# VectorE's order in the prologue of a one-core transformer block, and more constant products on TensorE

## The chip, the core and the metric

The kernel runs on one core of a Trainium2 chip. The metric is the device time of one execution in microseconds (us); the time of a kernel is the median of its runs. A profiled execution gives the trace; its times are counted from the start of the span. TensorE does matrix products, ScalarE copies and functions, VectorE element-wise work and maxima, GpSimd some more of it, and SyncE issues most of the transfers. Each engine takes its own instructions in the order in which they are written, and waits on semaphores for the others.

## The reference, cut to what matters

For each of 4 sequences of 512 tokens with 256 channels, three layers add up:

```python
e = one_hot(idx, 256)                                  # tokens
layer_one = pos_embd @ e                               # pos_embd: lower triangular Toeplitz of v
h = tril((e @ Wq.T) @ (layer_one @ Wk.T).T) @ (e @ Wv.T) + 0.001
h = h + attention(layernorm(h), qkv_w, qkv_b, out_w, out_b)   # 16 heads of 16, softmax
h = h + ffn(layernorm(h), W1, b1, W2, b2, scale)       # 1024 hidden, exact gelu, plus a product of 16 tokens
```

## The kernel before

All products run in a reduced 32-bit format; to hold the precision, each operand is split into a high half (a rounded copy) and a low half (the rest), and a product is two or three passes over the halves. One engine makes the high half, another subtracts it from the original for the low half.

The program is one prologue, then the same code for each of the four sequences (`sequence(b, more)`), in which the work of sequence b overlaps the first layer and the first scores of sequence b + 1. Nothing is planned at run time: the order of work on each engine is the order in which the code of that engine (`block.tensor`, `block.vector` and so on) is written, and semaphores tie the engines. The change touches three spots.

**The head of the prologue.** SyncE issues the loads: the two token matrices, the token row `idx_row` (semaphore `idx_in`), a small list `idx_cols` (`cols_in`), then the weights. TensorE multiplies the two token matrices (L1006); ScalarE writes the high half `g_mat[0]` (L453), VectorE the low half `g_mat[1]` (L647). VectorE also makes the transposed one-hots (`one_hotT`, L622, from the token row), the copy of the column list (L630), the four one-hots (`one_hot`, L626, from that copy), and the low halves of the weights (`weight_low(n)`, L642): n = 0 is the Toeplitz matrix, 1 the value matrix, 2 the attention's input weights `wqkvT`, 3 its output weights `woT`. GpSimd makes the high halves of these four (L373) and counts `split_h`; VectorE counts each low half in `split_l`, those of `g_mat` first. On TensorE the query products (L1015) wait for both low halves of `g_mat` and the transposed one-hots, the mix products (L1021) for the one-hots and `split_l` of 4, the value products (L1037) come next, then the attention of the first layer (L997), whose diagonal blocks VectorE masks (L671). Small selectors (`selections()`) are made on VectorE too; TensorE waits for them and for `woT` just ahead of the first sequence.

**The last maxima of the prologue.** For the softmax, TensorE computes score blocks (`scores_for_max(b, ahead, n)`, L1121) into a few banks, and VectorE takes the maximum of each (`max_of(n)`, L740). MG = 16, FFN_MAX = 20, LEAD = 21: the prologue does blocks 0 to 20, and the sequence the other 43. Blocks 16 to 19 share two banks, block 20 has one: it waits until maximum 19 is done. After the maxima, VectorE takes the low halves of two more query and key tiles (`qk_low(2)` and `qk_low(3)`, L724), which the first steps of the sequence need. Between the blocks TensorE runs constant products (`keep_busy`, L1134), whose result nobody reads.

**The boundary of two sequences.** The output of sequence b is added up in two halves (`add_low`, L962, semaphore `out_made`); TensorE waits for them before it uses two banks again in the first score blocks of sequence b + 1 (`scoresT_block(s, i)`, L1194: step s, head i).

Of the kernel before, what the change touches and what calls it, by code (L numbers as in the profile page):

```python
# [19 lines left out]
NT = T // P  # L20
# [11 lines left out]
LEAD = FFN_MAX + 1  # L32
# [17 lines left out]
def tower_kernel(nc, A):  # L50
    ctx = ExitStack()
    with ctx:
        def sb(name, shape, dt=F32):
            return ctx.enter_context(nc.sbuf_tensor(name, shape, dt))

        def sem(name):
            return ctx.enter_context(nc.semaphore(name))
# [27 lines left out]
        idx_col_i = sb("idx_col_i", [P, (B + 1) * NT], I32)  # L85
        idx_col = sb("idx_col", [P, (B + 1) * NT])
# [39 lines left out]
        def f32(ap):  # L126
            return ap.bitcast(F32)

        def flat(t):
            v = t[:]  # L130
            return v if len(v.shape) == 2 else v.rearrange("p a b -> p (a b)")
# [67 lines left out]
        cols_in = sem("cols_in")  # L199
# [8 lines left out]
        idx_ready = sem("idx_ready")  # L208
# [19 lines left out]
        def seq_waits(eng, b, ahead=0):  # L228

            def wait(name, k):  # L230
                eng.wait_ge(S[name], b * COUNT[name] + (ahead * COUNT[name] + k))
            return wait
# [387 lines left out]
        def _(dve):  # L620
            def one_hotT(j):
                dve.tensor_scalar(onehotT[:, j, :], idx_row, row_id[:, j:j + 1], None, ALU.is_equal)\  # L622
                    .then_inc(S["hotT_made"], 1)

            def one_hot(i, seq):
                dve.tensor_scalar(onehot[:, i, :], iota_free[:, :], idx_col[:, seq * NT + i:seq * NT + i + 1], None,  # L626
                                  ALU.is_equal).then_inc(S["hot_made"], 1)

            dve.wait_ge(cols_in, 16)
            dve.tensor_copy(idx_col[:, :], idx_col_i[:, :]).then_inc(idx_ready, 1)  # L630
            dve.wait_ge(idx_in, 16)
            dve.wait_ge(consts, 8)
            dve.wait_ge(idx_ready, 1)
            for j in range(ND):
                one_hotT(j)
            for i in range(NT):
                one_hot(i, 0)

            def weight_low(n):
                dst, at, width, _ = SPLITS[n]  # L640
                dve.wait_ge(split_h, n + 1)
                dve.tensor_tensor(flat(dst[1]), wstage[:, at:at + width], f32(flat(dst[0])), ALU.subtract)\  # L642
                    .then_inc(split_l, 1)

            for j in range(ND):
                dve.wait_ge(g_split_h, j + 1)
                dve.tensor_tensor(g_mat[1][:, j, :], bank[j][:, 0:D], f32(g_mat[0][:, j, :]), ALU.subtract)\  # L647
                    .then_inc(split_l, 1)
            for n in range(3):
                weight_low(n)  # L650

            def selections():
                dve.wait_ge(sel_zeroed, 4)
                for g in (0, 32):
                    dve.tensor_copy(sel1[0][:, g:g + 4], ident[:, 1:9:2]).then_inc(sel_made, 1)
                    dve.tensor_copy(sel2[0][:, SHIFTS + g:SHIFTS + g + 4], ident[:, 9:17:2]).then_inc(sel_made, 1)
                dve.tensor_copy(sel1[1][:, 64:68], ident[:, 1:9:2]).then_inc(sel_made, 1)
                dve.tensor_copy(sel2[1][:, SHIFTS + 64:SHIFTS + 68], ident[:, 9:17:2]).then_inc(sel_made, 1)
                dve.reduce_max(token_of[:, :], ident[0:LR, 0:LR].rearrange("p (g i) -> p i g", i=4), axis=AX.X)\
                    .then_inc(sel_made, 1)  # L660

            def mix_low(wait, j, banks=MIX):
                wait("mix_h", j + 1)
                dve.tensor_tensor(mixT[1][:, j, :], bank[banks[j]], f32(mixT[0][:, j, :]), ALU.subtract)\
                    .then_inc(S["mix_l"], 1)


            def att_mask(wait, k, banks):
                wait("att_sum", k + 1)
                diag = bank[banks[k]][:, P * k:P * (k + 1)]  # L670
                dve.tensor_tensor(diag, diag, causal[:, :], ALU.mult).then_inc(S["att_masked"], 1)  # L671
# [49 lines left out]
            def qk_low(wait, n):  # L721
                f = (2, 0, 3, 1)[n]
                wait("qk_h", n + 1)
                dve.scalar_tensor_tensor(out=qk[1][:, n % 2, :], in0=bank[QK[n]],  # L724
                                         scalar=qk_bias[:, f:f + 1], in1=f32(qk[0][:, n % 2, :]),
                                         op0=ALU.add, op1=ALU.subtract).then_inc(S["qk_l"], 1)

            def values(wait, i):
                wait("v_sum", i // 2 + 1)
                dve.tensor_tensor(  # L730
                    v_ext[:, i, :, 0:HD],
                    bank[V[i // 2]][:, D * (i % 2):D * (i % 2 + 1)].rearrange("p (h d) -> p h d", d=HD),
                    v_bias[:, :].rearrange("p (h d) -> p h d", d=HD), ALU.add).then_inc(S["v_made"], 1)

            def max_of(wait, n, first=False):

                g = n // MG
                at = n % MG
                wait("scores", n + 1)
                dve.reduce_max(row_max[:, g % 2, at:at + 1], bank[max_bank(n, first)], axis=AX.X)\  # L740
                    .then_inc(S["reduced"], 1)
# [7 lines left out]
            first = seq_waits(dve, 0)  # L749
            for j in range(ND):  # L750
                mix_low(first, j, MIX_ZERO)
            weight_low(3)
            selections()
            att_mask(first, 0, ATT_FIRST)
            for k in range(1, NT):
                att_mask(first, k, ATT_FIRST)
# [24 lines left out]
                qk_low(first, n)  # L781
            for i in range(NT):
                values(first, i)
            for n in range(MG):
                max_of(first, n, True)
            mix_low(seq_waits(dve, 0, 1), 0, MIX_FIRST)
# [1 line left out]
            mix_low(seq_waits(dve, 0, 1), 1, MIX_FIRST)  # L788
            for n in range(MG, LEAD):
                max_of(first, n)  # L790
            for n in (2, 3):
                qk_low(first, n)

            def sequence(b, more):

# [194 lines left out]
        def _(pe):  # L990
# [72 lines left out]
            first, second = seq_waits(pe, 0), seq_waits(pe, 0, 1)  # L1063
# [67 lines left out]
            def keep_busy(n, count):  # L1131

                for _ in range(count):
                    pe.matmul(bank[n], toep[0][:, 0:P], toep[0][:, :], start=True, stop=True)  # L1134
# [22 lines left out]
            for n in range(MG):  # L1157
# [7 lines left out]
                    mix_part(second, j, part, MIX_FIRST)  # L1165
                else:
                    keep_busy(7, 1)
            keep_busy(7, 3)
            turn_max(first, 0)
            scores_for_max(0, 0, MG)  # L1170
            keep_busy(7, 2)
            first("max_l", 1)
            for n in range(MG + 1, LEAD):
                scores_for_max(0, 0, n)
                keep_busy(7, 1)
            second("mix_l", ND)
            pe.wait_ge(split_l, ND + len(SPLITS))
            pe.wait_ge(sel_made, 7)
# [2 lines left out]
            def sequence(b, more):  # L1181

                wait, wait_next, wait_last = (seq_waits(pe, b, ahead) for ahead in (0, 1, -1))
# [43 lines left out]
                def more_scores(count):  # L1227
                    for n in islice(left, count):
                        scores_for_max(b, 0, n)
# [32 lines left out]
                for s in range(STEPS):  # L1262
                    g, kb = s // NT, s % NT
                    for i in range(GH):
                        if more and s == 0 and i < 2:


                            wait_next("qg_made", i + 3)
                            if b:
                                wait_last("out_made", i + 1)  # L1270
                        if (s, i) == (0, 2):
                            wait("qk_l", 3)
                            if more:
                                wait_next("mix_l", 1)
                        if more and (s, i) == (1, 0):
                            wait_next("mix_l", ND)
                        if more and (s, i) == (ATT_STEP + 2, 3):
                            wait_next("att_l", 3)
                        scoresT_block(s, i)
                        if not more and s == 0 and i < 2:  # L1280

                            wait_last("out_made", i + 1)
                        if (s, i) == (0, 2):
                            wait("qk_l", 4)
                        if s == STACK:
                            more_scores((0, 0, 2, 2)[i])
                        else:
                            more_scores(2 if i == 3 and s < 3 else 1)
                        if s >= LAST and i == 2:
                            weigh_values(s - 1)  # L1290
                        between(s, i)
                    if kb == 1 and g >= 1:
                        turn_out(g - 1)
                    if 0 < s < LAST:
                        weigh_values(s - 1)
# [142 lines left out]
                for k in range(NH - AHEAD, NH):  # L1438
                    n = ONE_BANK + 2 * (k - NH + AHEAD)
# [44 lines left out]
                    wait_next("max_l", 1)  # L1484
                    scores_for_max(b, 1, FFN_MAX)
                if more and not later:
                    keep_busy(6, 6)
                if later:
                    wait_next("qk_l", 3)
                    mix_product(wait_later, 0)  # L1490
# [4 lines left out]
            for b in range(B - 1):  # L1495
                sequence(b, True)
# [44 lines left out]
```

## Time and profile before

| what | value |
|---|---|
| median of 3 runs | 488.8 us (487.69 to 489.52) |
| the profiled execution | 488.15 us, of which the span is 486.3 us |
| TensorE busy | 461.3 us, 95% of the span |
| VectorE busy | 331.9 us, 68% |
| ScalarE busy | 263.8 us, 54% |
| GpSimd busy | 70.7 us, 15% |
| granted TensorE clock, mean | 0.994 |

Busy shares are means over the whole span. What sets the end at a given place is read from the chain of waits, which follows the last instruction back through what released each step. The timelines give each engine's instructions with the idle time ahead of them and its releaser in brackets. The granted clock is on record only from some way into the execution; ahead of that, the spacing of equal products tells the level.

### The profile page before, as it was taken

What the parts mean: (1) busy time and instruction counts of PE and PEld (TensorE: products, weight loads), DVE (VectorE), ACT (ScalarE), POOL (GpSimd) and SP (SyncE); (2) the same over time, 40 slices, a digit from 0 to 9 for tenths busy, and PEclk for the clock granted to TensorE, in tenths of its full rate; (3) what the DMA queues carried; (4) which work ended last, traced back from release to release, by engine and by line L of the source; (5) the groups of instructions that cost most, each with busy time, mean ns of one, the idle gap of its engine ahead of it and who ended that gap; (6) DMA issues with size and microseconds to landing.
All of it is one profiled execution on the core that took longest, in us unless ns stands there. A gap on an engine that the chain in (4) does not pass through costs nothing.

```text
span 486.3 us, 7067 instructions
## 1 busy us (share of the span) xinstructions
PE 461.3 (95%) x2585; PEld 319.6 (66%) x2585; DVE 331.9 (68%) x719; ACT 263.8 (54%) x480; POOL 70.7 (15%) x96
## 2 busy tenths in 40 slices
PE   3989999999999999999999999999999999998995
PEld 2877645566878855566878855566878844535784
DVE  2574997745867987835867987835876898715524
ACT  5555257676353476676453476666453356784441
POOL 4117600001200421001200431001210020001200
PEclk9989999999999999999999999999999999999999
DMA  7808434000360084000260084000270054000001
GB/s 219 246 1 112 111 61 68 1 3 21 64 69 1 14 185 67 1 3 14 65 75 1 14 184 67 1 3 1 51 81 1 10 101 67 1 3 0 1 1 44
DMA packets 18786, 24.74 MB, mean 51 GB/s; under 512 B 5952, under 2 KB 10432, under 8 KB 18752
## 3 DMA queue, kind: packets, MB, share of 16 engines
q1 hardware_dynamic: 17504, 20.88, 23.6%
q0 software_dynamic: 960, 3.15, 2.8%
q8 instruction: 21, 0.34, 0.3%
q10 hardware_dynamic: 288, 0.26, 0.2%
q14 instruction: 13, 0.11, 0.1%
HBM read 8.81 MB, written 2.62 MB: 24 GB/s over the span
## 4 chain that ended last, share of the span: by engine, by line
PE 82%; DVE 9%; ACT 3%; DMA 2%; issue 1%; SPq 1%; DVEq 0%; POOL 0%; ACTq 0%
PE bank L1205 13%; PE bank L1194 13%; PE bank L1121 11%; PE bank L1397 10%; PE bank L1386 10%; PE bank L997 8%; DVE row_max L740 5%; PE bank L1102 4%; PE bank L1301 2%; PE bank L1021 2%; PE bank L1015 2%; PE bank L1221 1%; PE bank L1085 1%; DMA idx_col_i<-in_idx_cols_dram 1%; DMA q_stack<-qk_l 1%
## 5 line engine op out<-in xcount | busy, mean ns | idle before, releaser
L740 DVE TENSOR_REDUCE row_max<-bank 128x1 f32<-128x512 f32 x256 | 163.1, 684 | 42.5 <-PE bank L1121 41.4
L543 ACT ACTIVATE probs<-bank 128x512 f32<-128x512 f32 x256 | 138.3, 602 | 74.1 <-PE bank L1194 73.6
L1121 PE MATMUL bank<-k_stack,q_stack 80*128 80x512 f32 x256 | 106.1, 420 | 4.1 <-DVE row_max L740 1.7
L1194 PE MATMUL bank<-q_stack,k_stack 98*128 98x512 f32 x256 | 99.3, 426 | 0.5 <-ACT probs L543 0.2
L1194 PEld LDWEIGHTS bank<-q_stack,k_stack 98*128 98x128 f32 x256 | 45.5, 189 | 57.2 <-ACT probs L543 34.9
L1205 PE MATMUL bank<-probs,v_ext 128*32 128x512 f32 x512 | 68.2, 605 | 0.7 <-ACT probs L543 0.7
L1121 PEld LDWEIGHTS bank<-k_stack,q_stack 80*128 80x128 f32 x256 | 48.2, 189 | 28.6 <-DVE row_max L740 18.9
L1397 PE MATMUL bank<-w_h,hot 128*128 128x272 f32 x256 | 57.0, 289 | 0.0
L380 POOL TENSOR_TENSOR rstd<-var_eps,minus_half 128x2 f32<-128x2 f32 x16 | 11.6, 722 | 232.6 <-DVE var_eps L691 232.6
L1397 PEld LDWEIGHTS bank<-w_h,hot 128*128 128x128 f32 x256 | 43.6, 189 | 0.9 <-ACT hot L581 0.6
L1397 PE MATMUL bank<-w_l,hot 128*128 128x272 f32 x128 | 36.9, 288 | 0.0
L587 ACT ACTIVATE probs<-bank,b_col 128x512 f32<-128x512 f32 x32 | 21.8, 681 | 26.0 <-PE bank L1392 26.0
L581 ACT ACTIVATE hot<-probs 128x512 fp32r<-128x512 f32 x32 | 20.3, 635 | 21.1 <-PE bank L1397 20.6
L917 DVE TENSOR_TENSOR hot<-probs,hot 128x512 fp32r<-128x512 f32 x32 | 21.9, 684 | 12.6 <-PE bank L1397 11.5
L487 ACT ACTIVATE qk_h<-bank,qk_bias 128x512 fp32r<-128x512 f32 x16 | 10.9, 687 | 29.0 <-PE bank L1102 29.0
L1397 PEld LDWEIGHTS bank<-w_l,hot 128*128 128x128 f32 x128 | 24.3, 190 | 2.2
L1386 PE MATMUL bank<-xT_h,w_h 128*128 128x512 f32 x64 | 22.0, 419 | 2.6 <-ACT xT_h L481 1.4
L431 POOL TENSOR_TENSOR h<-h,b_row 128x256 f32<-128x256 f32 x16 | 11.8, 765 | 73.3 <-PE bank L1397 60.0
L1386 PE MATMUL bank<-xT_h,w_l 128*128 128x512 f32 x64 | 22.1, 396 | 0.0
L718 DVE TENSOR_TENSOR xT_l<-bank,xT_h 128x512 fp32r<-128x512 f32 (+1 forms) x20 | 11.3, 581 | 15.7 <-ACT xT_h L481 15.7
L1205 PEld LDWEIGHTS bank<-probs,v_ext 128*32 128x32 f32 x512 | 10.1, 108 | 17.6 <-issue 11.7
L417 POOL TENSOR_TENSOR h<-tok,out_bias 128x256 f32<-128x256 f32 x16 | 11.2, 731 | 57.6 <-DMA out_dram<-h 57.6
(179 smaller groups left out, 741.8 us busy)
## 6 DMA issues: line engine op xcount, KB each, us to landing
k_stack<-qk_h SPq DMA_DIRECT2D x32, 128.0 KB, 3.9
q_stack<-qk_h SPq DMA_DIRECT2D x32, 128.0 KB, 5.1
k_stack<-qk_l SPq DMA_DIRECT2D x16, 128.0 KB, 4.4
q_stack<-qk_l SPq DMA_DIRECT2D x16, 128.0 KB, 5.4
out_dram<-h SPq DMA_DIRECT2D x14, 128.0 KB, 6.3
probs<-in_idx_dram SPq DMA_DIRECT2D x4, 256.0 KB, 4.2
probs<-in_wqkvT_dram SPq DMA_DIRECT2D x1, 768.0 KB, 7.2
probs<-in_w2T_dram SPq DMA_DIRECT2D x1, 768.0 KB, 8.7
```

The source lines that it names most:

```text
L543: act.activation(probs_ring[:, s % PROBS, i, :], bank[scoresT_bank(n)], ACT.Exp, scale=float(HD) ** -0.5).then_inc(S["exped"], 1)
L581: act.activation(hidT[0][:, k % RING_H, :], gelu[:, k % GELUS, :], ACT.Copy).then_inc(S["hid_h"], 1)
L587: act.activation(gelu[:, k % GELUS, :], bank[UP[k % 3]], ACT.Gelu, bias=b1_col[:, k:k + 1])\
L740: dve.reduce_max(row_max[:, g % 2, at:at + 1], bank[max_bank(n, first)], axis=AX.X)\
L917: dve.tensor_tensor(hidT[1][:, k % RING_L, :], gelu[:, k % GELUS, :], f32(hidT[0][:, k % RING_H, :]), ALU.subtract).then_inc(S["hid_l"], 1)
L997: last = pe.matmul(out, lhs(a, k), rhs(c, k), start=(n == 0), stop=(n == len(passes) - 1))
L1102: last = pe.matmul(bank[QK[n]], wqkvT[a][:, k, P * f:P * (f + 1)], tokT[c][:, k, :], start=(k == 0 and a == 0 and c == 0), stop=(k == ND - ...
L1121: pe.matmul(bank[max_bank(n, first)], q_stack[0:80, g % SLOTS, at + P * i:at + P * (i + 1)], k_stack[0:80, g % SLOTS, at:at + T], start=Tr ...
L1194: pe.matmul(bank[scoresT_bank(n)], k_stack[0:STK, g % SLOTS, T * i + P * kb:T * i + P * (kb + 1)], q_stack[0:STK, g % SLOTS, T * i:T * (i ...
L1205: last = pe.matmul(bank[6][VW * i:VW * (i + 1), :], v_ext[:, kb, GH * g + i, :], probs_ring[:, s % PROBS, i, :], start=(kb == 0), stop=(kb ...
L1386: pe.matmul(bank[UP[k % 3]], w1[a][:, j, P * k:P * (k + 1)], xT[c][:, j, :], start=(n == 0), stop=False)
L1397: last = pe.matmul(bank[SUM[i]][:, 0:WX], hidT[a][:, k % (RING_H, RING_L)[a], P * i:P * (i + 1)], w2[c][:, k, :], start=(k == 0 and n == 0 ...
```

## The change

In VectorE's program, the head of the prologue now makes the transposed one-hots, then the low half of the token query matrix, and only then copies the column list and makes the one-hots. The low half of `wqkvT` moves from there to a place behind the low parts of the mix; the low half of `woT` and the selectors move from that place to one ahead of the maxima. `qk_low(2)` and `qk_low(3)` move from behind maximum 20 to behind maxima 18 and 19. On TensorE, two constant products are added after block 15, one after block 16, and two each after blocks 17 to 19; two are taken out ahead of the last sequence. The waits for the output sums become one rule for all sequences but the first: the first half ahead of step 0, the second ahead of step 1.

```diff
-            dve.wait_ge(cols_in, 16)
-            dve.tensor_copy(idx_col[:, :], idx_col_i[:, :]).then_inc(idx_ready, 1)
+
             dve.wait_ge(idx_in, 16)
             dve.wait_ge(consts, 8)
-            dve.wait_ge(idx_ready, 1)
             for j in range(ND):
                 one_hotT(j)
-            for i in range(NT):
-                one_hot(i, 0)
...
                 dve.tensor_tensor(g_mat[1][:, j, :], bank[j][:, 0:D], f32(g_mat[0][:, j, :]), ALU.subtract)\
                     .then_inc(split_l, 1)
-            for n in range(3):
+            dve.wait_ge(cols_in, 16)
+            dve.tensor_copy(idx_col[:, :], idx_col_i[:, :]).then_inc(idx_ready, 1)
+            dve.wait_ge(idx_ready, 1)
+            for i in range(NT):
+                one_hot(i, 0)
+            for n in range(2):
                 weight_low(n)
...
             for j in range(ND):
                 mix_low(first, j, MIX_ZERO)
-            weight_low(3)
-            selections()
+            weight_low(2)
             att_mask(first, 0, ATT_FIRST)
...
             for i in range(NT):
                 values(first, i)
+            weight_low(3)
+            selections()
             for n in range(MG):
                 max_of(first, n, True)
...
             for n in range(MG, LEAD):
                 max_of(first, n)
-            for n in (2, 3):
-                qk_low(first, n)
+
+                if n >= LEAD - 3 and n < LEAD - 1:
+                    qk_low(first, n - LEAD + 5)
...
-            keep_busy(7, 3)
+            keep_busy(7, 5)
             turn_max(first, 0)
             scores_for_max(0, 0, MG)
-            keep_busy(7, 2)
+            keep_busy(7, 3)
             first("max_l", 1)
             for n in range(MG + 1, LEAD):
                 scores_for_max(0, 0, n)
-                keep_busy(7, 1)
+                keep_busy(7, 3 if n + 1 < LEAD else 1)
...
                             wait_next("qg_made", i + 3)
-                            if b:
-                                wait_last("out_made", i + 1)
+                        if b and s < 2 and i == 0:
+                            wait_last("out_made", s + 1)
...
                         scoresT_block(s, i)
-                        if not more and s == 0 and i < 2:
-
-                            wait_last("out_made", i + 1)
...
                 if more and not later:
-                    keep_busy(6, 6)
+                    keep_busy(6, 4)
```

## Rows read from the trace of the kernel before

**Rows 1.** The page, part 4: share of each engine in the chain.

```profile
PE 82%; DVE 9%; ACT 3%; DMA 2%; issue 1%; SPq 1%; DVEq 0%; POOL 0%; ACTq 0%
```

**Rows 2.** Chain of waits, first 80 us: start, us, what.

```profile
8.89 0.88 DVE hot L622 x2
9.78 1.41 DVE hot L626 x4
11.19 0.67 DVE g_mat_l L647 x2
...
15.88 2.90 PE bank L1021 x16
...
20.93 7.60 PE bank L997 x54
...
63.68 4.19 DVE row_max L740 x7
```

**Rows 3.** Timeline of VectorE: start, us, instruction, idle time before it and releaser.

```profile
8.58 0.18 DVE L630 CAST idx_col<-idx_col_i 128x20 f32<-128x20 int32 x1 [8.58 <-DMA idx_col_i<-in_idx_cols_dram]
```

**Rows 4.** Timelines of ScalarE and SyncE; then DMA issues, us to landing last.

```profile
8.13 0.38 ACT L453 ACTIVATE g_mat_h<-bank 128x256 fp32r<-128x256 f32 x1 [0.45 <-PE bank L1006]
...
1.79 0.47 SPq L244 DMA_DIRECT2D probs<-in_idx_dram  x1
...
probs<-in_idx_dram SPq DMA_DIRECT2D x1, 256.0 KB, 5.2
```

**Rows 5.** Timeline of GpSimd, high halves of Toeplitz and value matrices.

```profile
10.35 0.69 POOL L373 TENSOR_SCALAR toep_h<-probs 128x512 fp32r<-128x512 f32 x1 [5.87 <-DMA probs<-in_wvT_dram]
11.01 0.65 POOL L373 TENSOR_SCALAR wvT_h<-probs 128x512 fp32r<-128x512 f32 x1
```

**Rows 6.** Timeline of TensorE; then a stretch with TensorE's granted clock third from last.

```profile
11.90 1.22 PE L1015 MATMUL bank<-hot,g_mat_h 128*128 128x512 f32 x2 [3.80 <-DVE g_mat_l L647]
...
15.68 1.18 PE L1021 MATMUL bank<-toep_h,hot 128*128 128x512 f32 x4
...
17.34 0.81 PE L1021 MATMUL bank<-toep_h,hot 128*128 128x512 f32 x4
...
32.00:36.00 4.00, 3.03 (x11) 2.27 (x10) 3.27 (x7) 1.08 (x2) 0.00 (x0) 0.71 0.00 0
```

**Rows 7.** Timeline of VectorE, 14 to 55 us.

```profile
14.68 2.15 DVE L642 TENSOR_TENSOR wqkvT_l<-probs,wqkvT_h 128x1536 fp32r<-128x1536 f32 x1 [1.64 <-POOL wqkvT_h L373]
...
19.45 0.69 DVE L664 TENSOR_TENSOR tokT_l<-bank,tokT_h 128x512 fp32r<-128x512 f32 x1 [0.59 <-ACT tokT_h L472]
20.06 0.68 DVE L642 TENSOR_TENSOR woT_l<-probs,woT_h 128x512 fp32r<-128x512 f32 x1
...
22.36 0.30 DVE L671 TENSOR_TENSOR bank<-bank,causal 128x128 f32<-128x128 f32 x1 [0.99 <-PE bank L997]
...
46.96 7.44 DVE L740 TENSOR_REDUCE row_max<-bank 128x1 f32<-128x512 f32 x12 [5.27 <-PE bank L1121]
```

**Rows 8.** Timelines of VectorE and TensorE, 57 to 64 us.

```profile
58.53 2.55 DVE L740 TENSOR_REDUCE row_max<-bank 128x1 f32<-128x512 f32 x4
61.67 0.69 DVE L740 TENSOR_REDUCE row_max<-bank 128x1 f32<-128x512 f32 x1 [0.59 <-PE bank L1121]
62.28 1.40 DVE L724 SCALAR_TENSOR_TENSOR qk_l<-bank,qk_bias,qk_h 128x512 fp32r<-128x512 f32 x2
...
57.11 0.28 PE L1128 MATMUL bank<-one_r,row_max 128*16 128x128 f32 x1 [0.27 <-DVE row_max L740]
...
58.06 0.50 PE L1121 MATMUL bank<-k_stack,q_stack 80*128 80x512 f32 x1
58.40 0.39 PE L1134 MATMUL bank<-toep_h 128*128 128x512 f32 x1
```

**Rows 9.** The last boundary: timeline of TensorE, then chain of waits.

```profile
387.91 1.54 PE L1134 MATMUL bank<-toep_h 128*128 128x512 f32 x6
...
390.92 4.29 DVE row_max L740 x7
```

## Prediction

> **What bounds the kernel now.** I read the chain of waits first, because it says which engine's work sets the end. TensorE carries 82% of it and VectorE 9% [rows 1]. Most of the kernel is four sequences in which TensorE is saturated, and this change leaves nearly all of that alone. So the next view is the head of the chain [rows 2], where the reader should see a line of VectorE pieces ahead of TensorE's first big block: two transposed one-hots (0.88 us), four one-hots (1.41), the low half of the token query matrix (0.67, L647, ends at 11.86). Only then, at 11.90, TensorE begins the query products (L1015) [rows 6]. The timeline of VectorE [rows 3] shows that this line does not begin before 8.58, when the small column list lands. The query products need neither the column list nor the four one-hots; they stand behind them only in VectorE's order. What they do need was there earlier: the high half of the matrix, whose second piece ScalarE writes from 8.13 for 0.38, so until 8.51, and the token row, issued at 1.79 with 5.2 us to landing, so 7.0 [rows 4].
>
> The second place is near 58 to 68 us: seven maxima of VectorE are a piece of 4.19 us on the chain [rows 2], and ahead of them VectorE stood idle 0.59 for TensorE's score block and then did two low parts of queries and keys in 1.40 [rows 8].
>
> **Part 1, the token query matrix first.** In the new order VectorE does the transposed one-hots when the token row is in: from about 7.05 to 7.93. The first half of L647 then runs, the second waits for ScalarE at 8.51 and takes 0.67/2 = 0.34, so about 8.89 with the hand-over. TensorE starts at 8.94 where it started at 11.90: **2.96 us earlier**. Behind it on VectorE come the copy of the columns (0.18), its hand-over and the one-hots (1.41): done near 10.7. The one-hots are wanted by the mix products (L1021), which follow the query products, so the copy and the one-hots cost nothing as long as those take longer than 1.8 us; that cover is 3.78 us, from 11.90 to 15.68 [rows 6].
>
> The next thing late is the other input of the mix and value products: the low halves of the Toeplitz and value matrices. They hang on a load: GpSimd starts on it at 10.35, released by the DMA, and ends the value part at 11.01 + 0.65 = 11.66 [rows 5]. VectorE then needs one 128x512 subtraction, 0.68 as in the row of the output weights [rows 7], so 12.35 to 12.4. The query products, at their old pace, end at 8.94 + (15.68 - 11.90) = 12.72 [rows 6]. So this wait has 0.3 us of slack and the gain stays 2.96. If TensorE were faster the mix products could not start before 12.4, a gain of at most 15.68 - 12.40 = 3.28 there.
>
> SyncE's queue has three waits on these steps (transposed one-hots, column copy, first low halves). The first and third are met earlier than now. The copy ends at 9.1 and not 8.76, 0.3 us later; behind it stand only the reload of columns and the value rows' write, used much later. I cost it at nothing, 0.3 us on those at the worst.
>
> **The clock within part 1.** The first four mix products begin at 15.68 and stretch over 1.18, the third four, of the same sizes, take 0.81 [rows 6]: between them the clock goes from the 1.2 GHz level to 2.4 GHz. TensorE had then been at work without a stop for about 4.7 us, after 3.80 idle [rows 6]. I let the rise keep its distance from the start of the query products, which leaves 2.96 as it is. The Trainium skill, "TensorE: Matmul & The Clock Gate", section on the clock gate, says that the default state is the throttled one, that sustained activity releases it and that idleness restores it. By that the rise could come sooner than I let it, as the idle time shrinks from 3.80 to about 0.85; that is a rival below.
>
> **Part 2, the weights' low parts.** The third (128x1536, 2.15 us, now at 14.68) moves behind the two low parts of the mix (the second ends at 19.45 + 0.69 = 20.14). Until the first mask (22.36) VectorE has 2.2 us, of which the output weights and selectors filled 1.3 and 0.99 was idle [rows 7]. Shifted by 2.96 the window is 17.18 to 19.40 and 2.15 fits with about 0.1 to spare; I take zero, bounds 0 to 0.3 on the masks, which feed a 7.60 us block of TensorE [rows 2]. The output weights and the selectors (1.3 us) go ahead of the maxima, into 5.27 us in which VectorE waits for score blocks [rows 7]: zero. Their users on TensorE wait for them only at the start of the first sequence.
>
> **Part 3, the last maxima.** Of maxima 16 to 20 the order now is 16, 17, 18, low part 2, 19, low part 3, 20. Block 20 has one buffer, so TensorE starts it when maximum 19 is done: this is the 0.59 idle [rows 8], and low part 3 (0.67 to 0.74) covers it. The gain is 0.59 at most. Against it stand nine more constant products (2, 1, and 2 each behind blocks 17, 18 and 19) at (1.54 - 0.39)/5 = 0.23 [rows 9]. Two lie ahead of the turn of the maxima, where TensorE was idle 0.27: 0.46 - 0.27 leaves it late by up to 0.19. A block with three constants takes 0.34 + 3 x 0.23 = 1.03 of TensorE (0.34 from the rows at 58.06 and 58.40). So blocks 17, 18, 19 start near 58.3, 59.4, 60.4, and the last is done near 60.9. VectorE, at 0.62 a maximum ((2.55 - 0.69)/3), comes to maximum 19 at 58.6 + 3 x 0.62 + 0.67 = 61.1. TensorE stays just ahead, so the constants are hidden. Maximum 21 starts near 63.1 and not 63.6: **0.5 us**, bounds 0 (constants eat it) and 0.6. The maxima behind it are on the chain for 4.19 us and pass it on [rows 2]. For the clock the constants buy nothing that the trace shows, as products there run at 0.23 already.
>
> **Part 4, the last boundary.** Two constants fewer, and the wait for the second output sum moves from the second score block to the next step. TensorE waited for that sum, but VectorE's maxima are the chain there (4.29) and stand behind the same sum on VectorE [rows 9], so an earlier block does not start them earlier. I take 0.05; bounds -0.1 (the first wait now stands ahead of the block) to 0.1. At the other boundaries the wait is only loosened, and VectorE's order is the same: zero.
>
> **Sum.** 2.96 + 0.5 + 0.05 = 3.5 us. Against the profiled execution, 488.15 (span 486.3 and 1.85 around it), that gives 484.65; this execution lies 0.65 below the median of the three runs, 488.8. From the median: **485.3**, or 0.72% less. Some 0.5%, 2.4 us, is about what a measurement of this kernel can tell from no change, so the forecast is clear of it by 1 us.
>
> **Rivals.**
>
> *The clock rises early.* If TensorE has the full clock from 8.94, the query products end long before 12.4 and the mix starts there, 3.28 early; the mix itself loses its slow quarter, 1.18 - 0.81 = 0.37. With parts 3 and 4: 4.2, so 484.6. Further on, the granted clock was 0.71 in 32 to 36 [rows 6], that is 0.29 x 4/0.5 = 2.3 us at the lower level, costing half of it, 1.2. If the shifted stage misses that dip as well: 483.4. For: the idle time goes from 3.80 to 0.85. Against: TensorE works until 8.1 now too (11.90 less 3.80), and the products from 11.90 are slow all the same; and the shift moves the later stage as a whole.
>
> *A transfer takes the place of the order.* The low halves hang on the DMA that releases GpSimd at 10.35 [rows 5]. Beyond 0.3 us of slack each us by which it lands later comes off the gain; with 1.5 us later 1.2 is lost and the time is 486.5, with 3 us 488.0. For: it is one of a row of loads that are in flight together, and it is the one for which GpSimd sits idle. Against: no step of the change touches what is ahead of it. That the change does not do what it says is the far end of this: if the token row landed with the columns, at 8.5, the one-hots and both halves would be done at 10.1, 1.2 us worse, 486.5 as well.
>
> *Slower: the clock stays low.* The price is half a microsecond for each at 1.2 GHz. The mix, value and attention blocks are 18.78 - 15.88 + 28.53 - 18.78 = 12.65 us of TensorE without a break [rows 2]. The rise came 4.7 us after the start of the query products; if it came over 11.7 us after (past 20.6), the extra 7 us at half speed would cost all 3.5. Any later and the kernel is slower than before; were the whole block at half speed, it would end near 12.9 + 2 x 12.65 = 38.2 and not 28.53, and the kernel near 498. For: the clock did fall again in 32 to 36, after a stage of short products and waits. Against: the stretch is one unbroken piece of the chain now, and no wait is added where the 0.3 of slack holds.
>
> **How the numbers follow.** Forecast 62% (484.2 to 486.3: part 1 from 2.6 to 3.3, part 3 from 0 to 0.6, and the runs' own spread), early clock 18% (483.2 to 484.6), transfer or token row late 15% (486.3 to 488.5), clock low 5% (488.8 to 498). The range of 8 in 10 leaves out the tails of the last two and the best of the second: 483.4 to 487.0. Faster by over 0.5% (below 486.36): 62 + 18 less 2 at the edge, 78%. Within: 15 + 2, and 2 of the last case, 19%. Slower (above 491.2): the other 3%.
>
> **What would show it.** Right: the query products start near 8.9, released by L647; the mix near 12.7; VectorE's 2.15 us piece ends before the first mask; the run of maxima starts near 44.0 and not 46.96 [rows 7]; no idle time of VectorE ahead of maximum 20. Wrong: TensorE idle ahead of the mix with GpSimd or a DMA as releaser, masks late behind the 2.15 us piece, or TensorE late on blocks 17 to 19, with constants running while VectorE waits.

## The result, and the profile after

The changed kernel is slower: 490.56 us (median of 22 executions) against 488.9 (22 of the kernel before), ratio 1.0054, 95% interval 1.0032 to 1.0075. The forecast was 485.3, with 483.4 to 487.0 as the range. The profiled execution takes 494.68, with a span of 492.8 where it was 486.3, and a mean granted clock of 0.975 where it was 0.994. Those two executions lie further apart than the medians, 6.5 us and 1.7, since their clocks do. So places are read from the traces and sizes from the medians. Medians are of all executions; the ratios, which are not quotients of the medians, and the granted clocks of the table leave out the few executions set aside as slow, among them e2's at 510.49 us (clock 0.847) and e3's at 1801.4 us.

The chain of waits of the changed kernel, first 80 us (start, us, what), answers to [rows 2]:

```profile
7.90 0.88 DVE hot L622 x2
8.78 0.67 DVE g_mat_l L643 x2
...
9.50 3.99 PE bank L1018 x8
13.49 2.89 PE bank L1024 x16
...
18.53 7.59 PE bank L1000 x54
...
39.22 1.18 DVE woT_l L638
40.41 2.27 DVE sel_h L656
...
42.74 3.37 DVE sel_h L656
...
46.18 1.15 DVE sel_l L658
...
47.59 0.61 DVE row_max L741
...
66.16 4.29 DVE row_max L741 x7
```

The head does what it should: the query products (now L1018) start at 9.50 and not at 11.90, and everything up to 38 us is 2.2 to 2.4 early. Then a piece stands on the chain that was not on it before: VectorE's low half of the output weights and the selectors, 39.2 to 47.6. Its timeline (start, us, instruction, idle time and releaser) shows why:

```profile
39.14 1.27 DVE L638 TENSOR_TENSOR woT_l<-probs,woT_h 128x512 fp32r<-128x512 f32 x1
40.33 2.35 DVE L656 CAST sel_h<-one_r 128x4 fp32r<-128x4 f32 x1
42.59 0.16 DVE L657 CAST sel_h<-one_r 128x4 fp32r<-128x4 f32 x1
42.66 3.45 DVE L656 CAST sel_h<-one_r 128x4 fp32r<-128x4 f32 x1
46.02 0.16 DVE L657 CAST sel_h<-one_r 128x4 fp32r<-128x4 f32 x1
46.09 1.24 DVE L658 CAST sel_l<-one_r 128x4 fp32r<-128x4 f32 x1
...
47.52 3.11 DVE L741 TENSOR_REDUCE row_max<-bank 128x1 f32<-128x512 f32 x5
```

Copies of four columns take 0.16 us each, or 2.35, 3.45 and 1.24. GpSimd's timeline of the same stretch has the ends of the long ones in it:

```profile
39.81 2.84 POOL L391 TENSOR_TENSOR w_l<-xn,w_h 128x1024 fp32r<-128x1024 f32 x1
42.61 3.47 POOL L391 TENSOR_TENSOR w_l<-probs,w_h 128x1536 fp32r<-128x1536 f32 x1
46.04 1.26 POOL L391 TENSOR_TENSOR w_l<-attT,w_h 128x512 fp32r<-128x512 f32 x1
```

39.81 + 2.84 is 42.65, and the first long copy ends at 42.68; 46.08 and 46.11; 47.30 and 47.33. Each long copy ends with a subtraction of GpSimd. The output weights' subtraction, 0.68 in [rows 7], takes 1.27 here beside the first two of GpSimd's. So the maxima start at 47.52, not at the 44.7 at which the first score block was ready, and 0.56 later than before [rows 7]. TensorE has run three score blocks by then, and its fourth waits for the first of the maxima (47.59 + 0.61 = 48.20 in the chain). It pays twice, by the wait and by the clock. Its timeline and the stretches (length; busy us of TensorE, its weight loads, VectorE, ScalarE, GpSimd; granted clock third from last):

```profile
48.24 0.80 PE L1124 MATMUL bank<-k_stack,q_stack 80*128 80x512 f32 x1 [2.33 <-DVE row_max L741]
```

```profile
44.00:48.00 4.00, 1.65 (x6) 1.06 (x6) 4.00 (x6) 0.23 (x1) 3.70 (x3) 1.00 1.06 121
48.00:52.00 4.00, 3.75 (x9) 2.98 (x10) 3.68 (x7) 0.00 (x0) 3.08 (x4) 0.50 0.50 131
52.00:56.00 4.00, 4.00 (x16) 3.44 (x15) 2.34 (x5) 0.60 (x1) 3.37 (x5) 0.65 0.46 137
...
396.00:400.00 4.00, 4.00 (x15) 1.55 (x14) 3.50 (x6) 1.86 (x4) 0.33 (x1) 0.52 0.70 154
400.00:404.00 4.00, 4.00 (x13) 2.75 (x10) 2.02 (x3) 2.06 (x4) 2.46 (x4) 0.50 0.00 0
404.00:408.00 4.00, 4.00 (x16) 1.54 (x16) 2.22 (x6) 1.52 (x3) 0.00 (x0) 0.70 0.02 4
```

At the end of 2.33 us of waiting the clock falls to the 1.2 GHz level, from 48.0 to 54.8. It falls again behind the last boundary, 396 to 406, where it was full before. The seven maxima of [rows 2] start at 66.16 where they started at 63.68: the head's 2.4 early have become 2.5 late. Nearly all of the rest of the 6.5 us between the two spans comes at the boundary: in the two chains, a run of value products behind it starts at 411.74 and not at 405.44, 6.3 us late.

### The profile page after: what moved, and what is told of

Same layout as the page of the kernel before. It is cut to its first block, busy times and chain, and to the rows that moved or that the text cites. A ratio compares the mean times of both kernels' runs of the same rounds, so it can differ in the third digit from the quotient of the medians.

```text
span 492.8 us, 7079 instructions
## 1 busy us (share of the span) xinstructions
PE 469.4 (95%) x2592; PEld 324.7 (66%) x2592; DVE 339.5 (69%) x719; ACT 264.3 (54%) x480; POOL 71.0 (14%) x96
## 4 chain that ended last, share of the span: by engine, by line
PE 84%; DVE 9%; ACT 3%; DMA 1%; issue 1%; DVEq 0%; SPq 0%; POOL 0%; ACTq 0%
PE bank L1208 13%; PE bank L1197 13%; PE bank L1124 11%; PE bank L1397 10%; PE bank L1386 10%; PE bank L1000 8%; DVE row_max L741 4%; PE bank L1105 4%; PE bank L1024 2%; PE bank L1301 2%; PE bank L1018 2%; PE bank L1224 1%; PE bank L1088 1%; DMA probs<-in_idx_dram 1%; PE bank L1392 1%
## 5 line engine op out<-in xcount | busy, mean ns | idle before, releaser
L1124 PE MATMUL bank<-k_stack,q_stack 80*128 80x512 f32 x256 | 108.6, 430 | 5.4 <-DVE row_max L741 3.8
L1197 PE MATMUL bank<-q_stack,k_stack 98*128 98x512 f32 x256 | 100.7, 431 | 0.3 <-ACT probs L543 0.2
L1208 PE MATMUL bank<-probs,v_ext 128*32 128x512 f32 x512 | 69.9, 618 | 0.7 <-ACT probs L543 0.7
L1124 PEld LDWEIGHTS bank<-k_stack,q_stack 80*128 80x128 f32 x256 | 49.8, 196 | 29.1 <-DVE row_max L741 20.0
L1208 PEld LDWEIGHTS bank<-probs,v_ext 128*32 128x32 f32 x512 | 10.2, 109 | 18.4 <-issue 11.8
```

What stands on the lines that cost most here:

```text
L1124: pe.matmul(bank[max_bank(n, first)], q_stack[0:80, g % SLOTS, at + P * i:at + P * (i + 1)], k_stack[0:80, g % SLOTS, at:at + T], start=Tr ...
L1197: pe.matmul(bank[scoresT_bank(n)], k_stack[0:STK, g % SLOTS, T * i + P * kb:T * i + P * (kb + 1)], q_stack[0:STK, g % SLOTS, T * i:T * (i ...
L1208: last = pe.matmul(bank[6][VW * i:VW * (i + 1), :], v_ext[:, kb, GH * g + i, :], probs_ring[:, s % PROBS, i, :], start=(kb == 0), stop=(kb ...
```

## The experiments

All kernels, each with the kernel before measured beside it:

| kernel | median, us | before | ratio (95% interval) | granted clock of its executions |
|---|---|---|---|---|
| changed | 490.56 | 488.9 | 1.0054 (1.0032 to 1.0075) | 0.938 to 0.994 |
| e1 selectors early | 485.13 | 489.72 | 0.9927 (0.9900 to 0.9955) | 0.989 to 0.997 |
| e2 selectors as reductions | 486.60 | 489.72 | 0.9948 (0.9923 to 0.9972) | 0.982 to 0.994 |
| e3 boundary undone | 489.32 | 489.72 | 1.0017 (0.9993 to 1.0041) | 0.981 to 0.992 |
| e4 selectors early, boundary undone | 484.21 | 489.72 | 0.9914 (0.9879 to 0.9949) | 0.995 to 0.998 |
| e5 as e4, no added constants | 485.11 | 488.1 | 0.9946 (0.9911 to 0.9980) | 0.978 to 0.998 |
| e6 as e5, old order of the maxima | 485.99 | 488.1 | 0.9962 (0.9933 to 0.9992) | 0.982 to 0.997 |
| e7 before, selectors late alone | 492.69 | 488.1 | 1.0081 (1.0047 to 1.0115) | 0.972 to 0.991 |
| e9 as e4, third low half early | 485.86 | 488.51 | 0.9944 (0.9921 to 0.9967) | 0.991 to 0.999 |
| e10 as e4, four constants | 485.34 | 488.51 | 0.9936 (0.9906 to 0.9966) | 0.983 to 0.997 |
| e11 as e4, new waits | 483.60 | 488.51 | 0.9917 (0.9880 to 0.9954) | 0.986 to 0.999 |
| e12 e4 again | 484.13 | 488.51 | 0.9902 (0.9872 to 0.9931) | 0.991 to 0.999 |

**e1: the selectors elsewhere.** They go into a stretch ahead of the mix's low parts in which VectorE was idle 2.41 us and GpSimd waits for a load.

```diff
+            selections()
             first = seq_waits(dve, 0)
             for j in range(ND):
                 mix_low(first, j, MIX_ZERO)
...
             weight_low(3)
-            selections()
```

> The changed kernel with the selectors made ahead of the mix's low parts, where VectorE was idle 2.41 us, and not beside GpSimd's feed-forward subtractions. Theory A (VectorE's copies for the selectors are held by GpSimd's instructions: 2.35 and 3.45 us for copies that took 0.16; TensorE then idles 2.33 us and drops to half clock from 48.0 to 54.8): the copies take 0.16 each again, the maxima start near 44.7 and not 47.5, the clock stays at 2.4 GHz from 45 to 60 us, and the first step of the sequence (value products of step 0) comes 4.5 to 5.5 us earlier than in the changed kernel, 2.5 to 3.5 us earlier than before. Theory B (the constant products between the last maxima, or the shifted prologue itself, make TensorE late): the copies are short but the first step stays within 1 us of the changed kernel. The last boundary is as in the changed kernel, so the time is 486 to 490 by A, depending on the clock there, and 489 to 494 by B.

The result is Theory A's. VectorE's timeline of e1 has short copies and an early run of maxima, and TensorE's has the value products of step 0, which started at 70.92 in the changed kernel and at 68.35 before:

```profile
12.29 0.16 DVE L656 CAST sel_h<-one_r 128x4 fp32r<-128x4 f32 x1
...
42.55 7.43 DVE L741 TENSOR_REDUCE row_max<-bank 128x1 f32<-128x512 f32 x12 [4.79 <-PE bank L1124]
```

```profile
63.49 1.06 PE L1208 MATMUL bank<-probs,v_ext 128*32 128x512 f32 x8
```

That is 7.4 us earlier than in the changed kernel, more than the 4.5 to 5.5 expected, because in this execution the clock also missed the fall near 31 us. The time is 0.7% below before, and the median lies in the range that the forecast had for the whole change. That is in part luck: e1's clocks, 0.989 to 0.997, are above those of most executions of the kernel before, which the forecast's sum did not count on.

**e2: the same place, another form.** Each copy becomes a maximum over an axis of one element.

```diff
-                    dve.tensor_copy(sel1[0][:, g:g + 4], ident[:, 1:9:2]).then_inc(sel_made, 1)
+                    dve.reduce_max(sel1[0][:, g:g + 4], ident[:, 1:9:2].unsqueeze(2), axis=AX.X).then_inc(sel_made, 1)
```

> The changed kernel with the six small copies of the selectors written as maxima over an axis of one element, at the same place beside GpSimd's subtractions. Theory A1 (it is the copies' form that waits for GpSimd; by the Trainium skill, SBUF - State Buffer, section Who interferes with whom, a copy may take the port pair that VectorE shares with GpSimd, and a reduction does not): each takes 0.15 to 0.3 us, VectorE is free near 41.5, the maxima start near 44.7, and the time equals that of the kernel with the early selectors within 0.5 us. Theory A2 (the place alone counts, anything small of VectorE's with SBUF operands waits there): the reductions take 2 to 3.5 us in sum per GpSimd instruction as the copies did, and the time is that of the changed kernel.

The result is A1's. VectorE and GpSimd of e2 at the place that the selectors have in the changed kernel:

```profile
36.71 1.28 DVE L638 TENSOR_TENSOR woT_l<-probs,woT_h 128x512 fp32r<-128x512 f32 x1
37.91 0.14 DVE L656 TENSOR_REDUCE sel_h<-one_r 128x4 fp32r<-128x4 f32 x1
...
38.23 0.14 DVE L659 TENSOR_REDUCE sel_l<-one_r 128x4 fp32r<-128x4 f32 x1
```

```profile
37.40 2.83 POOL L391 TENSOR_TENSOR w_l<-xn,w_h 128x1024 fp32r<-128x1024 f32 x1
```

Six reductions of 0.14 lie inside one GpSimd instruction that held a copy for 2.35 us in the changed kernel. So it is the form of VectorE's instruction that waits. This agrees with the Trainium skill, "SBUF — State Buffer", section "Who interferes with whom": VectorE's copies may take a port pair that it shares with GpSimd, whole instruction against whole instruction, a reduction does not, and a VectorE instruction with two inputs in SBUF contends with a GpSimd instruction that reads SBUF. The output weights' subtraction, which has two such inputs, went from 0.68 to 1.28. The expected time, within 0.5 us of e1, missed: 486.6 against 485.13, with overlapping intervals. The run of maxima starts within 0.01 us of e1's in the two traces (42.56, 42.55), so in these two the copies make no difference; e2's profiled execution has a fall of the clock at the last boundary, 387.6 to 394.5, which e1's has not. Whether such falls make the difference of the medians is not shown.

**e7: that part of the change alone, in the kernel before.**

```diff
-            weight_low(3)
-            selections()
             att_mask(first, 0, ATT_FIRST)
...
             for i in range(NT):
                 values(first, i)
+            weight_low(3)
+            selections()
```

> The kernel before, with one part of the change alone: the output weights' low half and the selectors between the values and the maxima. Theory A (the selectors' copies are held by GpSimd's subtractions wherever the two meet): copies of 2 to 3.5 us again, the maxima start 2 to 4 us later than 46.96, TensorE idles and may fall to half clock for some 7 us, so 492 to 495. Theory B (the shift of the prologue by the new head is what makes them meet): copies of 0.16 us and the time of the kernel before.

The result is Theory A's: 0.8% slower than before, with the same long copies beside the same subtractions (VectorE, then GpSimd):

```profile
43.18 2.34 DVE L655 CAST sel_h<-one_r 128x4 fp32r<-128x4 f32 x1
...
45.51 3.44 DVE L655 CAST sel_h<-one_r 128x4 fp32r<-128x4 f32 x1
...
50.35 3.70 DVE L740 TENSOR_REDUCE row_max<-bank 128x1 f32<-128x512 f32 x6
```

```profile
42.67 2.82 POOL L391 TENSOR_TENSOR w_l<-xn,w_h 128x1024 fp32r<-128x1024 f32 x1
45.45 3.46 POOL L391 TENSOR_TENSOR w_l<-probs,w_h 128x1536 fp32r<-128x1536 f32 x1
```

So the shift of the head is not needed for it. The maxima start 3.4 us later than the 46.96 of [rows 7].

**e3 and e4: the last boundary undone**, in the changed kernel and with early selectors.

```diff
-                        if b and s < 2 and i == 0:
-                            wait_last("out_made", s + 1)
+                            if b:
+                                wait_last("out_made", i + 1)
...
                         scoresT_block(s, i)
+                        if not more and s == 0 and i < 2:
+                            wait_last("out_made", i + 1)
...
-                    keep_busy(6, 4)
+                    keep_busy(6, 6)
```

> The changed kernel with its last part undone: six constant products again ahead of the last sequence, and the waits for the output sums where they were. Theory A (two constants fewer, with the block of scores for maxima starting earlier and then waiting, let the clock fall at the last boundary, 396.2 to 406.4, which cost 4.0 us in the profiled execution): the clock stays at 2.4 GHz there, and the median falls by 1 to 4 us against the changed kernel, as not every execution may fall. Theory B (that stretch of half clock is chance and as frequent without the edit): same median within 0.5 us and half clock there in a part of the executions.

> Early selectors and the last boundary undone: what is left of the change is the order at the head of the prologue, the third low half, the output weights' low half, the last maxima and the constants there. Theory A (the two mechanisms are all that went wrong): 2.4 to 3.0 us of the head and 0.5 of the last maxima are left, so 485.3 to 486.2 against 488.9, ratio 0.993. Theory B (something else in the change also costs): above 0.997.

e3 lies 0.4% nearer to before than the changed kernel did (1.0017 and 1.0054, measured apart); the intervals overlap a little, so the boundary costs something like 1 to 2 us and is the smaller cause. e4 against e3, measured side by side, gives the place of the selectors alone: 489.32 - 484.21 = 5.1 us. e4 is a little better than Theory A's 485.3 to 486.2. No execution of it had a granted clock below 0.995; of the kernel before, beside it, none was above 0.994. So what is left of the change gives more than the 3.5 us of work in the forecast's sum, and the higher clock is the likely reason; e5, e6 and e8 look for where.

**e5, e6 and e8: the last maxima.** e5 takes the nine constants out of e4, e6 the new order too; e8 is the kernel before, profiled once more (490.28 us).

```diff
-            keep_busy(7, 5)
+            keep_busy(7, 3)
...
-            keep_busy(7, 3)
+            keep_busy(7, 2)
...
-                keep_busy(7, 3 if n + 1 < LEAD else 1)
+                keep_busy(7, 1)
```

> The kernel with early selectors and the old boundary, without the nine constant products that the change adds between the last maxima; the new order of the maxima stays. Theory A (the constants are hidden and bring nothing, as the prediction has it): same time within 0.5 us of the kernel with them, 484.2, and the same granted clock, 0.995 to 0.998. Theory B (they hold the clock: without them TensorE waits between blocks 16 and 20 and the clock falls in part of the executions): the clock of some executions is at or below 0.99, and the median 1 to 3 us longer. Theory C (they cost): 0.2 to 0.5 us shorter.

> The same without the constants and with the two low parts behind maximum 20, as before: what is left is the head of the prologue and the three moved low halves. Theory A (the order of the maxima is worth the 0.59 us of idle time that it covers): 0.45 us longer than the kernel without constants alone, VectorE idle 0.6 ahead of maximum 20. Theory B (it is worth more, through the clock): longer by 1 us or more, with a lower granted clock.

> The kernel before, a second profile: where the granted clock falls in another execution of it. Theory A (it falls at the waits of TensorE in the stage of the last maxima, 57 to 64 us, and at the last boundary, 387 to 391, in part of the executions): a stretch of half clock near 58 to 68 or 388 to 398. Theory B (only near 33 us, as in the first profile): no other stretch.

The stretches of e6, of e8 and, for comparison, of e4 (columns as above):

```profile
56.00:60.00 4.00, 2.98 (x11) 1.65 (x10) 3.41 (x6) 0.42 (x1) 0.00 (x0) 1.00 0.28 70
60.00:64.00 4.00, 3.58 (x9) 1.94 (x9) 4.00 (x8) 2.46 (x5) 0.00 (x0) 0.81 0.55 106
64.00:68.00 4.00, 4.00 (x15) 1.86 (x13) 3.31 (x6) 1.79 (x4) 0.00 (x0) 0.50 0.23 26
```

```profile
56.00:60.00 4.00, 3.26 (x13) 1.61 (x11) 3.93 (x8) 0.27 (x1) 0.66 (x1) 1.00 0.03 9
60.00:64.00 4.00, 3.44 (x10) 2.42 (x9) 3.35 (x7) 1.19 (x2) 0.00 (x0) 0.65 0.27 66
64.00:68.00 4.00, 4.00 (x10) 3.05 (x10) 3.80 (x7) 2.52 (x5) 0.00 (x0) 0.50 0.79 131
```

```profile
56.00:60.00 4.00, 3.59 (x15) 2.48 (x14) 3.91 (x7) 0.97 (x2) 0.00 (x0) 1.00 0.65 128
60.00:64.00 4.00, 3.90 (x13) 1.76 (x12) 4.00 (x7) 3.48 (x7) 0.00 (x0) 1.00 0.62 71
64.00:68.00 4.00, 4.00 (x23) 1.87 (x26) 3.54 (x7) 2.18 (x5) 0.00 (x0) 1.00 0.00 0
```

They bear out Theory B of e5 and Theory A of e8: without the constants the clock falls in this stage, from 62.5 to 69.3 in e6 and from 61.2 to 71.4 in the kernel before, in some executions. e5's and e7's profiles have a fall there too, from 58.3 and from 68.6. The first profile of the kernel before had been one without. So it is four of five profiles; with the constants none of the nine, those of the changed kernel, e1 to e4 and e9 to e12, shows a fall between 56 and 80 us. In the clocks: of the 13 executions of e4 and e12 the lowest is 0.991, while half of e6's 12 are at or below that. In the ratios the step from e4 and e12 to e5 is 0.3 to 0.4% and the intervals overlap, so the worth of the constants is about 1 to 2 us as an estimate, and not sharper. The order itself shows in the trace of e6, where VectorE is idle again ahead of maximum 20:

```profile
59.05 0.69 DVE L741 TENSOR_REDUCE row_max<-bank 128x1 f32<-128x512 f32 x1 [0.59 <-PE bank L1123]
```

In e5's trace 0.23 us of it is left, at the lower clock; in e4's, with the constants, it is gone. 485.99 - 485.11 = 0.9 us goes the same way, between the 0.45 of Theory A and the 1 us of Theory B, with overlapping intervals.

**e9: the third low half.** It returns to its place ahead of the low parts of the mix.

```diff
-            for n in range(2):
+            for n in range(3):
                 weight_low(n)
...
-            weight_low(2)
             att_mask(first, 0, ATT_FIRST)
```

> The kernel with early selectors and the old boundary, with the third low half (the attention's input weights) back ahead of the low parts of the mix. Theory A (the new place behind them is needed once the head is early: GpSimd ends that high half only near 14, so VectorE would reach the first low part of the mix about 1 to 2 us late): TensorE waits for it ahead of the attention of the first layer, and the time is 1 to 2 us longer than 484.2. Theory B (the wait is absorbed by the value products): same time within 0.5 us.

The result is Theory A's: 485.86 against 484.13 of e12, measured side by side. The two rows of e9 that make it are VectorE's wait for GpSimd's high half and TensorE's for the mix's low part:

```profile
14.13 2.15 DVE L638 TENSOR_TENSOR wqkvT_l<-probs,wqkvT_h 128x1536 fp32r<-128x1536 f32 x1 [1.96 <-POOL wqkvT_h L373]
```

```profile
17.56 0.51 PE L1039 MATMUL bank<-wvT_h,hot 128*128 128x256 f32 x2 [1.57 <-DVE tokT_l L665]
```

**e10 to e12: which half of the boundary edit.** e10 is e4 with four constants there, e11 is e4 with the new waits, e12 is e4 again.

> Early selectors, old waits at the boundary, but four constant products there as in the change. Theory A (the two constants hold the clock): the granted clock of about half of the executions is 0.989 to 0.991, as it was with the whole boundary edit, and the median 0.5 to 2 us longer than 484.2. Theory B (the moved waits do it): all executions at 0.994 or more, same median.

> Early selectors, six constant products at the boundary, but the change's waits there. Theory A (the two constants hold the clock): all executions at 0.994 or more and a median within 0.5 us of 484.2. Theory B (the moved waits let the blocks run early, so that TensorE's later idle time falls together): half of the executions at 0.989 to 0.991, 0.5 to 2 us longer.

> The kernel with early selectors and the old boundary once more, beside the three others on one chip: 484 to 485, granted clock 0.995 to 0.998 in nearly all executions, ratio to before 0.990 to 0.994. If its clock spreads to 0.989 here too, the boundary edit is not what separates them.

It is the constants. With four, seven of e10's 11 executions have a clock of 0.990 or less; with six, none of e12's, and one of e11's eight. In the profiles the clock falls at this boundary in three of the four kernels with four constants (the changed kernel, e2 and e10, not e1), and in none of the ten profiles with six. e12 kept only four of its six executions in the 0.995 and more that was expected; the other two have 0.991 and 0.992. TensorE's timeline and a stretch of e10:

```profile
385.76 1.07 PE L1137 MATMUL bank<-toep_h 128*128 128x512 f32 x4
...
388.82 0.50 PE L1124 MATMUL bank<-k_stack,q_stack 80*128 80x512 f32 x1 [1.29 <-DVE h L965]
```

```profile
392.00:396.00 4.00, 4.00 (x14) 1.43 (x12) 2.98 (x5) 1.51 (x3) 1.00 (x2) 0.50 0.52 134
```

The 0.47 us of products taken out come back as waiting, 1.29 where e12 has 0.83, since VectorE's sum sets the pace, and the clock can fall behind it. The new waits cost nothing that can be seen: e11 is at 483.6 and e12 at 484.13. e4 and e11 beat both kernels, by 0.8 to 1.0% against before.

## Why the prediction was right or wrong

**Part 1** held in its mechanism. The query products start at 9.50 in the profiled execution, where 8.94 was forecast: VectorE starts when the token row lands, at 7.90 and not at the 7.05 worked out from [rows 4]. In the other kernels with the new head they start at 8.85 to 9.40, but for 10.54 in e10. In eight of the eleven traces with the new head, e1, e9 and six more, TensorE has the full clock from the first of them (e1: a pair takes 0.73 us and not 1.22), which is the rival of the early clock; and then the mix waits for the low half of the value matrix, as worked out, until 12.4 in e1. But in e6, e10 and e12 the clock fell again inside the query products: their first four mix products stretch over 1.44 and not 0.85. In the remaining three of the eleven (the changed kernel, e4, e11) the pair takes 1.22, with the same wait ahead of it: 0.93 us in e11 and in e9. What decides between the early clock and the late one was not tried, and the forecast gave the early clock too little, 18%. In the profile of before [rows 6], in e7 and in e8 TensorE stood idle 3.80, 3.91 and 5.16 us there and the pair took 1.22. That agrees with the direction of the rule in the Trainium skill, "TensorE: Matmul & The Clock Gate", section on the clock gate, that idleness restores the throttled state.

**Part 2 failed**, and it decides the sign. The step is "The output weights and the selectors (1.3 us) go ahead of the maxima, into 5.27 us in which VectorE waits for score blocks [rows 7]: zero." The idle time was there, but the duration was taken from a place where GpSimd does nothing. At the new place GpSimd runs four subtractions in a row. Its timeline of the kernel before shows them inside the very idle time that part 2 counts on, 41.7 to 46.96:

```profile
42.27 2.39 POOL L391 TENSOR_TENSOR w_l<-xn,w_h 128x1024 fp32r<-128x1024 f32 x1
44.62 3.49 POOL L391 TENSOR_TENSOR w_l<-probs,w_h 128x1536 fp32r<-128x1536 f32 x1
```

The 1.3 us became 8.4 (39.14 to 47.52), and VectorE came 2.8 us late to the first score block. Against the kernel before, the first maximum is 0.56 late and maximum 16 is 3.05 late (61.65 and 58.60); most of the 2.5 between lies in the stretch of low clock. e1, e2, e4 against e3, and e7 each show this; e4 against e3 puts it at 5.1 us in the median. The other half of part 2 held: the third low half takes 1.75, ends at 19.41 and the mask starts at 19.94 for want of TensorE; e9 prices the move at 1.7 us.

**Part 3** held in the work that it saves: maximum 16 is 3.05 us late and the seven maxima behind the low parts are 2.48 late, so 0.57 where 0.5 was forecast. "For the clock the constants buy nothing that the trace shows" was true of that one execution and wrong of the kernel: in others the clock falls there, and the constants stop it.

**Part 4** was forecast at 0.05, bounds -0.1 to 0.1. The waits fit; the two constants do not. Taking them out costs 0.9 to 1.2 us in the median (e1 against e4, e10 against e12, with overlapping intervals), by the clock again.

**The sum** of the parts as measured: e4 and e12 give 4.4 to 5.5 us of gain, the selectors cost 5.1 and the two constants about 1, so 0.6 to 1.7 slower, where the changed kernel is 1.7 slower. None of the rivals was the one that decided the time. The slower one had the clock, but in the wrong place: not staying low at the start, but falling after a new wait. My three rivals were all about TensorE and the transfers; none asked what VectorE's moved instructions meet on GpSimd.

## What to carry to other kernels

A duration belongs to its place: before work moves into idle time of VectorE, look at what GpSimd runs in that stretch, and take the durations of VectorE's copies and two-input operations from a row beside such work, or write a small copy as a reduction. A constant product in a wait cost nothing here as long as the wait was longer, and whether it is needed is not read from one execution but from the granted clocks of a dozen.

## What was not expected of the hardware

A copy of four columns can take 3.45 us, over twenty times its 0.16, beside a GpSimd subtraction. The copies did not lengthen that subtraction: it takes 2.84 us where it took 2.39 in the kernel before, but 2.85 in e1 and 2.83 in e2 as well, where no copy runs beside it and the output weights' two-input subtraction does. And a single wait of TensorE need not be long for the clock to fall: in e6 waits of 0.47 and 0.56 us between score blocks, then two of 0.16, stand ahead of a fall of 6.8 us, and in e8 waits of 0.27, 0.47 and 0.56 ahead of one of 10.2 us. The first profile of the kernel before has the same waits, 0.27, 0.47, 0.56, 0.15 and 0.16, and no fall; with the constants a single wait of 0.41 is left in this stage, and no profile falls. What decides among executions with the same waits is not shown.
